# Neighbour rows picked by TensorE: two columns a tile in the first batch, one column in six tiles of each later batch

## The chip, the cores and the metric

One core of a Trainium2 chip runs the kernel. The metric is the time of one execution in device microseconds. Before the change it is 4249.43 us, the median of three runs (4246.7 to 4252.9).

## The reference

Two graph layers on 8 batches of 2048 nodes with 256 channels. `adj` is a 0/1 matrix of 2048 x 2048 for each batch.

```
# layer 0
h    = max(layernorm(x), 0)
pri  = -arange(N);  scores = where(adj != 0, pri, -inf)
vals, idx = top_k(scores, 25)               # the 25 lowest-numbered neighbours
feats = h[idx], -inf where there are fewer  # (N, 25, 256)
agg  = feats.max(over the 25);  agg = max(agg, 0) where degree <= 25
x1   = x + relu(concat(h, agg) @ W0 + b0)
# layer 1
h    = max(layernorm(x1), 0) @ W1
e    = leaky_relu(h@a1 [:, None] + h@a2 [None, :], 0.4)
att  = softmax(where(adj > 0, e, -1e20), axis=1)
out  = x1 + gelu(att @ h)
```

The part that the change touches is `h[idx]`: for each of 128 nodes of a tile, 25 rows of 256 fp32 values out of the batch's 2048.

## The kernel before

A batch is 16 tiles of 128 nodes; tile `v` of the program is `b * 16 + t`. Each engine has its own program, written out by hand, and they meet at semaphores. There is no planner: the order on an engine is the order of the code, and a wait holds everything behind it on its engine.

**Gathers (GpSimd, L433 to L458).** The normalised rows of a batch lie in DRAM in `table[tb]`. For each tile GpSimd issues 25 indirect DMAs; each takes one neighbour column of `idx` (128 indices) and brings 128 rows into a slot of `gb`. They come in two chunks of 13 and 12 (`CHUNKS`). Chunk `c` of the next tile may start when VectorE has reduced chunk `c` of this one (`maxed[c]`).

**A step (one tile `v`), VectorE, L1050 and on:** reduction over chunk 1 of tile `v` into `hl` (`chunk_max(o, 1, v, u)`, L836), scaling of the words, statistics of a pair of rows `xn` for the next batch (tiles 6 to 13), then `x1` (L1099), which waits for TensorE's `out0_done`; statistics, search of the 25 neighbours of tile `v + 3`, normaliser, and the reduction over chunk 0 of tile `v + 1`.

**TensorE, L1245 and on:** transposes of `hl` (L1253, wait for `maxed[1]` and `h_saved`), products with `w0` and the bias (L1257, L1258), an attention item `av` of the batch before (L1189, 8 products of 128x128 by 128x256), transposes of the signs of tile `v + 4` in two halves (L1165), transposes of `y1` (L1268), the word products (L1174 to L1178), the products with `w1` (L1275, L1277, called `h1` below), and a second `av`. In batch 0 there is no `av`.

**ScalarE** copies between PSUM and SBUF, and does signs, ReLU and exp. **Attention** of batch `b - 1` runs beside the tiles of batch `b`: in tiles 0 to 7 (first sweep) VectorE and ScalarE build the weights from `val`, `s1_all`, `edge`, `ps_n`, and TensorE uses one half of them; in tiles 8 to 15 (second sweep) the other half comes back from DRAM (`p_rest`) and VectorE has little of it. So in tiles 8 to 15 `val`, `s1_all` and `ps_n` lie idle, and in batch 0 they lie idle all along; there `h_all` still holds the rows of batch 0.

**SP** issues all other transfers, in one order (`step`, L322 to L370). At tile 15 of the last batch it loads `edge` 0 and 1 (L323), from which ScalarE makes `nbt` and its like (L667) for VectorE's early values, which stand ahead of the last tile's reduction on VectorE (L1057 to L1062).

Of the kernel before, what the change touches and what calls it, by code (L numbers as in the profile page):

```python
# [32 lines left out]
P = 128  # L33
# [36 lines left out]
def graph_layers(nc, x, adj, W0, b0, W1, a1, const_f, const_i, out):  # L70
    ctx = ExitStack()
    with ctx:
# [6 lines left out]
        def sem(name):  # L79
# [48 lines left out]
        top2 = sb("top2", [P, 32], fp32)  # L128
# [17 lines left out]
        edge = [sb(f"edge{u}", [P, 2, N], u8) for u in range(2)]  # L146
# [27 lines left out]
            "blocked_ready", "val_ready", "relu_ready", "relu_read", "leaky_ready", "exp_ready", "hz_ready", "av_done",  # L174
            "sweep_done", "gelu_done", "xo_in", "res_ready", "out_stored", "order")}
# [31 lines left out]


# [32 lines left out]
        def _(sp):  # L241
# [16 lines left out]
            def load_edge(bt_, t, u):  # L258

                sp.dma_start(edge[u][:, :, :], edges_t[bass.ds(bt_ * N + (t % 8) * 2 * P, 2 * P), :]  # L260
                             .rearrange("(k p) n -> p k n", p=P)).then_inc(edge_in[u], 16)
# [51 lines left out]
            def step(b, tb, t, n, a, l, e, w, last, new, old):  # L313
# [19 lines left out]
                if e:  # L333
# [127 lines left out]
        def _(act):  # L461
# [100 lines left out]

            def flush(f):
# [7 lines left out]
            def step(b, i, u, t, n, a, l, new, old, fl):  # L571
# [145 lines left out]
        def _(dve):  # L717
# [57 lines left out]
            def search(o, a, u, find_words, find_nodes):  # L775
# [23 lines left out]
                if find_nodes:  # L799
                    dve.wait_ge(order, nn)  # L800
                    nn = o.mark(V.max(top2[:, 0:8], nodes))
                for r in range(1, 4):
# [3 lines left out]
                    if find_nodes:  # L806
                        dve.wait_ge(order, nn)
                        nn = o.mark(V.match_replace(work, top2[:, 8 * r - 8:8 * r], nodes if r == 1 else work, 0.0))
# [6 lines left out]
                    if find_nodes:  # L815
                        dve.wait_ge(order, nn)
                        nn = o.mark(V.max(top2[:, 8 * r:8 * r + 8], work))
# [5 lines left out]
                if find_nodes:  # L823
                    dve.wait_ge(order, nn)
                    V.tensor_scalar(idx[u][:, :], top2[:, 0:KEEP], -1.0, float(N), ALU.mult, ALU.add
                                    ).then_inc(S["idx_ready"], 1)
# [11 lines left out]

            o = Order(order)
# [4 lines left out]
            dve.wait_ge(S["consts_in"], 16 * 3)  # L844
            V.tensor_copy(cb[:, :], val[1][:, 0:C_COLS]).then_inc(S["bf16_ready"], 1)
# [97 lines left out]
            def last_chunk_max(o, u):  # L943

                rows = go_last
                dve.wait_ge(gathered[1], LAST * 16 * CHUNKS[1] + SLOTS * 16)
# [3 lines left out]
                dve.wait_ge(last_gathered, 16 * (CHUNKS[1] - SLOTS))  # L950
# [13 lines left out]
            def early_value(o, j):  # L964

                dve.wait_ge(S["h_saved"], LAST)
                dve.wait_ge(S["blocked_ready"], (NB - 1) * TILES + j + 1)
# [84 lines left out]
            def step(o, b, i, u, t, n, words, nodes, l, g, new, old, fl):  # L1052
# [36 lines left out]
                if l:  # L1089
                    if n:  # L1090
# [4 lines left out]
                        n3 = o.mark(V.bn_stats(bn6[:, 1, :], xn[u][:, 1, :]))  # L1095
                    dve.wait_ge(S["out0_done"], v + 1)
# [59 lines left out]
        def _(pe):  # L1156
            T = nc.tensor

            def transpose_signs(a):
                pe.wait_ge(S["signed"], a + 1)  # L1160
                pe.wait_ge(S["words_read"], a)
                for half in range(2):
                    pe.wait_ge(S["edges_ready"], 2 * a + half)
                    for m in range(PAIRS):
                        ins = T.transpose(sgt[:, m * P:(m + 1) * P],  # L1165
                                          sg[:, (half * PAIRS + m) * P:(half * PAIRS + m + 1) * P], identb)
                    ins.then_inc(S["signs_transposed"], 1)
# [214 lines left out]
```

## Time and profile before

| | |
|---|---|
| median of 3 runs | 4249.43 us (4246.7 to 4252.9) |
| span of the profiled execution | 4235.3 us |
| around the span (median less span) | 14 us; the profiled execution's own time is not listed apart from its span |
| GpSimd busy | 3075.4 us (73%), 3205 instructions |
| VectorE busy | 3347.6 us (79%), 7214 instructions |
| TensorE busy | 2671.4 us (63%), mean granted clock 0.725 |
| ScalarE busy | 2009.5 us (47%), 2704 instructions |
| DMA | 860.12 MB, mean 203 GB/s |

No engine is near 100%, but the share of busy time leaves out how long GpSimd takes between two gathers: its busy share and the gap that the profile calls "issue" belong together. The kernel has stages: tiles 0 to 7 of a batch from the second on are heavy for VectorE (93 to 97% in stretches of 100 us), tiles 8 to 15 are light (62 to 71%), and batch 0 (the first 540 us) is lighter still for TensorE (39 to 42%). So each stage is read apart.

### The profile page before, as it was taken

Reading aid. Unit: us, or ns where it says so; the run is one execution under the profiler, and the core shown is the slowest. Engines: PE = TensorE matmul, PEld = TensorE weight load, DVE = VectorE, ACT = ScalarE, POOL = GpSimd, SP = SyncE. Lnnn points to the kernel's source line nnn. Section 1 sums busy time; section 2 is a strip of 40 time slices with the busy share of each in tenths; the row PEclk is TensorE's granted clock in tenths of the full one; section 3 lists DMA queues with packets and bytes.
Section 4 is the critical chain, followed back from the end, with each engine's and each line's share of the span. In section 5 each row is a group of like instructions: output and inputs, shape, how many; then the busy total and the mean of one; then the engine's idle time right before and its main releaser. Section 6 shows DMA issues by size and latency. Waiting matters only on the chain. (4 is left out here: it accounts for less than half of the span.)

```text
span 4235.3 us, 44096 instructions
## 1 busy us (share of the span) xinstructions
PE 2671.4 (63%) x13568; PEld 1983.7 (47%) x13568; DVE 3347.6 (79%) x7214; ACT 2009.5 (47%) x2704; POOL 3075.4 (73%) x3205
## 2 busy tenths in 40 slices
PE   3334346666666666666666766666666676666679
PEld 2222234455444544454444554445444554545458
DVE  5666679966898769986799867997679976898666
ACT  4223246632666326652366424664246632565236
POOL 5777777777777777777777777777777777777750
PEclk9655557777777776777776777777777777777789
DMA  6555556666666666667666666667667666666551
GB/s 218 166 161 180 175 180 214 216 217 211 212 221 209 226 217 195 221 210 230 215 197 216 216 226 202 212 210 229 214 204 232 200 223 218 210 220 201 178 164 54
DMA packets 412785, 860.12 MB, mean 203 GB/s; under 512 B 67331, under 2 KB 248454, under 8 KB 396166
## 3 DMA queue, kind: packets, MB, share of 16 engines
q0 software_dynamic: 153600, 419.64, 32.4%
q1 hardware_dynamic: 258950, 437.67, 30.4%
q8 instruction: 108, 1.77, 0.2%
q14 instruction: 127, 1.04, 0.1%
HBM read 714.43 MB, written 142.61 MB: 202 GB/s over the span
## 5 line engine op out<-in xcount | busy, mean ns | idle before, releaser
L454 POOL DMA_INDIRECT gb<-h_table,idx x3196 | 3070.0, 961 | 1017.7 <-issue 966.9
L1189 PE MATMUL ps_av<-hz,lk 128*128 128x256 f32 x3584 | 1075.1, 466 | 85.9 <-DVE hz L919 85.9
L836 DVE TENSOR_REDUCE hl<-gb 128x256 f32<-128x3328 f32 x127 | 734.2, 5781 | 359.1 <-DMA gb<-h_table,idx 359.1
L1189 PEld LDWEIGHTS ps_av<-hz,lk 128*128 128x128 f32 x3584 | 847.3, 243 | 309.1 <-issue 157.0
L836 DVE TENSOR_REDUCE gb<-gb 128x256 f32<-128x3328 f32 x128 | 748.2, 5845 | 5.3 <-DMA gb<-h_table,idx 5.3
L1253 PE MATMUL ps_l<-cf,hl 128*128 128x128 f32 x508 | 117.1, 374 | 659.7 <-issue 471.2
L1257 PE MATMUL ps_l<-w,hcat 128*128 128x256 f32 x1016 | 456.2, 626 | 85.7 <-ACT hcat L604 85.7
L604 ACT COPY hcat<-ps_l 128x512 f32<-128x512 f32 x127 | 74.4, 586 | 818.3 <-PE ps_l L1253 811.5
L471 ACT ACTIVATE sg<-ps_c 128x1024 bf16<-128x1024 bf16 x256 | 260.1, 1016 | 337.3 <-PE ps_c L1165 323.5
L1253 PEld LDWEIGHTS ps_l<-cf,hl 128*128 128x128 f32 x508 | 77.0, 189 | 706.1 <-issue 706.1
L1257 PEld LDWEIGHTS ps_l<-w,hcat 128*128 128x128 f32 x1016 | 306.6, 316 | 195.2 <-ACT hcat L604 129.5
L1165 PE MATMUL ps_c<-cb,sg 128*128 128x128 bf16 x2048 | 178.3, 237 | 301.0 <-ACT stage L474 270.0
L554 ACT ACTIVATE ps_n<-val,s2p 128x512 f32<-128x512 f32 x448 | 291.7, 685 | 159.0 <-DVE lk L908 158.8
L1099 DVE SCALAR_TENSOR_TENSOR x<-ps_l,xl 128x256 f32<-128x256 f32 x127 | 53.7, 422 | 336.3 <-PE ps_l L1258 336.3
L908 DVE SCALAR_TENSOR_TENSOR lk<-val,ps_n 128x512 f32<-128x512 f32 x448 | 288.6, 684 | 21.3 <-ACT ps_n L554 21.2
L1165 PEld LDWEIGHTS ps_c<-cb,sg 128*128 128x128 bf16 x2048 | 138.5, 106 | 351.1 <-ACT stage L474 293.4
L1275 PE MATMUL ps_l<-w,h1t 128*128 128x257 f32 x508 | 261.4, 669 | 42.0 <-ACT h1t L627 42.0
L882 DVE CUSTOM_DVE_ANT_0 val<-nbt,s_all 128x512 f32<-128x512 bf16 x448 | 283.5, 685 | 1.2 <-DVE s_all L936 1.0
L474 ACT ACTIVATE stage<-ps_c 128x1024 uint8<-128x1024 bf16 x256 | 260.0, 1016 | 0.0
L466 ACT ACTIVATE sg<-ad 128x2048 bf16<-128x2048 int32 x128 | 243.7, 1904 | 6.0 <-DMA ad<-in_adj 5.9
L560 ACT ACTIVATE lk<-lk,nb 128x2048 f32<-128x2048 f32 x112 | 223.6, 1997 | 5.3 <-DVE lk L908 5.3
L643 ACT COPY h_acc<-ps_l 128x257 f32<-128x257 f32 x128 | 47.9, 374 | 370.4 <-PE ps_l L1277 368.0
(171 smaller groups left out, 3696.1 us busy)
## 6 DMA issues: line engine op xcount, KB each, us to landing
ad<-in_adj SPq DMA_DIRECT2D x128, 1024.0 KB
p_rest<-lk SPq DMA_DIRECT2D x112, 512.0 KB, 3.5
lk<-p_rest SPq DMA_DIRECT2D x112, 512.0 KB
gb<-h_table,idx POOLq DMA_INDIRECT x3196
edges_t<-stage SPq DMA_DIRECT2D x32, 1024.0 KB, 7.0
edge<-edges_t SPq DMA_DIRECT2D x64, 512.0 KB, 6.8
xl<-in_x SPq DMA_DIRECT2D x128, 128.0 KB
hl<-h_table SPq DMA_DIRECT2D x128, 128.0 KB
```

The costliest lines, as they stand in the source:

```text
L454: pool.indirect_dma_start(gb[c][:, s + (c > 0), :], None, table[tb], bass.IndirectOffsetOnAxis(idx[u][:, k:k + 1], 0)).then_inc(gathered[c ...
L466: nc.scalar.activation(sg[:, :], ad[u][:, :], ACT.Sign).then_inc(S["signed"], 1)
L471: nc.scalar.activation(bits[:, tiles, :], sgt.rearrange("p (m n) -> p m n", n=P), ACT.Square).then_inc(S["bits_ready"], 1)
L474: nc.scalar.activation(stage[:, tiles, col:col + P], sgt.rearrange("p (m n) -> p m n", n=P), ACT.Relu).then_inc(S["edges_ready"], 1)
L554: nc.scalar.activation(ps_n[:, k % 2 * PIECE:(k % 2 + 1) * PIECE], val[jj][:, p:p + PIECE], ACT.Relu, scale=1 - SLOPE, bias=s2p[:, bass.ds ...
L836: V.tensor_reduce(dst, gb[c][:, :, :].rearrange("p k c -> p c k"), AX.X, ALU.max).then_inc(maxed[c], 1)
L882: ins = V.tensor_tensor_reduce(out=val[jj][:, p:p + PIECE], in0=nbt[:, p:p + PIECE], in1=s1_all[:, p:p + PIECE], scale=1.0, scalar=-3e38, ...
L908: ins = V.scalar_tensor_tensor(out=q[:, p:p + PIECE], in0=val[jj][:, p:p + PIECE], scalar=SLOPE, in1=ps_n[:, k % 2 * PIECE:(k % 2 + 1) * P ...
L1165: ins = T.transpose(sgt[:, m * P:(m + 1) * P], sg[:, (half * PAIRS + m) * P:(half * PAIRS + m + 1) * P], identb)
L1189: ins = T.matmul(ps_av[:, k * C:(k + 1) * C], lk[jj][:, k * P:(k + 1) * P], hz[jj][:, :], start=False, stop=False)
L1257: T.matmul(ps_l[:, 0:C], hcat[:, k, :], w0[:, k, :], start=k == 0, stop=False)
L1275: T.matmul(ps_l[:, 0:C + 1], h1t[:, k, :], w1[:, k, :], start=k == 0, stop=k == 1)
```

## The change

In batch 0, tiles 1 to 15 gather 23 columns instead of 25; in batches 1 to 7, tiles 10 to 15 gather 24. The rows for the left-out columns (the last ones of chunk 1) are made on the core. TensorE spreads a column of found keys over all partitions (`spread`: the column, broadcast, times the identity); VectorE compares that with a table of places into 16 matrices of 128x128 of zeros and ones (`one_hot`); TensorE multiplies these with the batch's 2048 rows in SBUF, 16 products added up in `ps_n` (`pick`); ScalarE copies the 256 or 512 columns into the slots of `gb` (`copy_picks`). In batch 0 the rows are those in `h_all`; in later batches SP loads them into `val` at tile 8, two transfers of 1 MB (128x8x256 fp32 each). The matrices lie in `s1_all` and, for a second column, in `edges`.

```
+        def picks(g):
+            if g < TILES:
+                return 2 if g else 0
+            return 1 if g % TILES >= 10 else 0
+        onehot = [s1_all[:, :], edges[:, :, :].rearrange("p u n -> p (u n)").bitcast(fp32)]
+        spread_keys = [ps_n[:, 512 + i * P:512 + (i + 1) * P] for i in range(2)]
+        picked_rows = [ps_n[:, i * C:(i + 1) * C] for i in range(2)]
 SP
                 if last and t == 15:
                     sp.wait_ge(S["edges_stored"], 16 * 4 * b + 16 * 5)
                     sp.wait_ge(S["blocked_ready"], b * 16)
+                    sp.wait_ge(S["picked"], picked_before(LAST + 1))
                     load_edge(b, 0, 0)
                     load_edge(b, 1, 1)
...
+                    if t == 15:
+                        sp.wait_ge(S["picked"], picked_before(b * TILES + TILES))
                     load_edge(eb, nt, nt % 2)
...
                 if old and not before and l:
                     store_p(it - 1, 1)
+                if new and t == 8 and picks_before((b + 1) * TILES) > picks_before(b * TILES):
+                    sp.wait_ge(S["leaky_ready"], b * TILES)
+                    for half in range(2):
+                        sp.dma_start(val[half][:, :].rearrange("p (k c) -> p k c", c=C),
+                                     table[tb][half * HALF:(half + 1) * HALF, :].rearrange("(k p) c -> p k c", p=P)
+                                     ).then_inc(S["rows_in"], 16)
 GpSimd
+            nc.gpsimd.iota(place[:, :], [[-P, TILES]], base=N, channel_multiplier=-1, ...)
-                        for s in range(n):
+                        for s in range(n - picks(g) if c else n):
 ScalarE
+            def copy_picks(g):
+                act.wait_ge(S["picked"], picked_before(g + 1))
+                act.wait_ge(maxed[1], g + 1)
+                nc.scalar.copy(pick_slots(g), ps_n[:, 0:picks(g) * C]).then_inc(S["picks_copied"], 1)
...
                 if a:
                     evacuate_signs(v + 4, (v + 4) % 8 * P, 1)
+                if v < LAST and picks(v + 1) == 1:
+                    copy_picks(v + 1)
...   # behind the copy of h1t:
+                if v < LAST and picks(v + 1) > 1:
+                    copy_picks(v + 1)
 VectorE
             def chunk_max(o, c, g, u=0):
-                dve.wait_ge(gathered[c], (g + 1) * (16 * CHUNKS[c]))
+                dve.wait_ge(gathered[c], 16 * gathers_before(c, g + 1))
+                if c and picks(g):
+                    dve.wait_ge(S["picks_copied"], picked_before(g + 1))
...
+            def one_hot(g, i):
+                dve.wait_ge(S["keys_spread"], picked_before(g + 1))
+                dve.wait_ge(S["picked"], picked_before(g))
+                V.tensor_tensor(onehot[i].rearrange("p (m n) -> p m n", n=P),
+                                spread_keys[i].unsqueeze(1).to_broadcast([P, TILES, P]),
+                                place[:, :].unsqueeze(2).to_broadcast([P, TILES, P]), ALU.is_equal
+                                ).then_inc(S["onehot_ready"], 1)
...   # in step, behind the statistics of xn and ahead of the wait for out0_done:
+                    if v < LAST:
+                        for k in range(picks(v + 1)):
+                            one_hot(v + 1, k)
 TensorE
+            def pick(g, i):
+                b = g // TILES
+                pe.wait_ge(S["onehot_ready"], picks_before(g) + i + 1)
+                if b:
+                    pe.wait_ge(S["rows_in"], 32 * b)
+                else:
+                    pe.wait_ge(S["hn_ready"], PAIRS)
+                pe.wait_ge(S["picks_copied"], picked_before(g))
+                for m in range(TILES):
+                    ins = T.matmul(picked_rows[i], onehot[i][:, m * P:(m + 1) * P], rows_of(b, m), start=m == 0, stop=m == TILES - 1)
+                if i == picks(g) - 1:
+                    ins.then_inc(S["picked"], 1)
...
+                spread(v + 1)
...
                 if a:
-                    transpose_signs(v + 4)
+                    transpose_signs(v + 4, 0)
+                if picks(v + 1) > 0:
+                    pick(v + 1, 0)
+                if a:
+                    transpose_signs(v + 4, 1)
                 if l:
                     pe.wait_ge(S["y1_ready"], v + 1)
...
+                if picks(v + 1) > 1:
+                    pick(v + 1, 1)
                 if a:
                     make_words(v + 4)
```

TensorE's program, one step of batch 0, before (`sg` are signs, `y` is `y1`):

```order
L1253 MATMUL ps_l<-cf,hl 128x128 x4
L1257 MATMUL ps_l<-w,hcat 128x256 x4
L1258 MATMUL ps_l<-bias,ones 128x256
L1165 MATMUL ps_c<-cb,sg 128x128 x16
L1268 MATMUL ps_l<-cf,y 128x128 x2
L1174 MATMUL ps_c<-cb,sg 128x16 x16
L1176 MATMUL ps_c<-cb 128x256
L1178 MATMUL ps_c<-cb,sg 128x16 x16
L1275 MATMUL ps_l<-w,h1t 128x257 x2
L1277 MATMUL ps_l<-h1t,wa 128x128 x2
```

The same step after the change (`top` the found keys, `s_all` and `edges` the 0/1 matrices, `h_all` the rows):

```order
L1249 MATMUL ps_n<-cf,top_1 128x128 x2
L1352 MATMUL ps_l<-cf,hl 128x128 x4
L1356 MATMUL ps_l<-w,hcat 128x256 x4
L1357 MATMUL ps_l<-bias,ones 128x256
L1237 MATMUL ps_c<-cb,sg 128x128 x8
L1263 MATMUL ps_n<-h_all,s_all 128x256 x16
L1237 MATMUL ps_c<-cb,sg 128x128 x8
L1371 MATMUL ps_l<-cf,y 128x128 x2
L1263 MATMUL ps_n<-h_all,edges 128x256 x16
L1272 MATMUL ps_c<-cb,sg 128x16 x16
L1274 MATMUL ps_c<-cb 128x256
L1276 MATMUL ps_c<-cb,sg 128x16 x16
```

The spreads stand ahead of the step, one pick between the two halves of the sign transposes, the other between the transposes of `y1` and the words; the `h1` products follow as before.

SP's program around tile 15 of the last batch, before, with the semaphores waited for:

```order
L363 DMA x_rows<-x_0 128x256 [waits stats_ready]
L260 DMA edge<-edges_t 128x2x2048 [waits blocked_ready,edges_stored]
L260 DMA edge<-edges_t 128x2x2048
L311 DMA lk<-p_rest 128x1024 [waits av_done,p_stored1]
L311 DMA lk<-p_rest 128x1024 [waits av_done,p_stored0]
```

And after:

```order
L401 DMA x_rows<-x_0 128x256 [waits stats_ready]
L295 DMA edges<-edges_t 128x2x2048 [waits picked,blocked_ready,edges_stored]
L295 DMA edges<-edges_t 128x2x2048
L346 DMA lk<-p_rest 128x1024 [waits av_done,p_stored1]
L346 DMA lk<-p_rest 128x1024 [waits av_done,p_stored0]
```

The order is the same; the first load of `edge` has one wait more, for the last pick, and the loads of `lk` stand behind it.

## Rows read from the trace of the kernel before

**Rows 1.** Waits of GpSimd: engine, line, waited for: us in total, times, longest us

```profile
POOL gb L454 <- issue: 966.9, 3159, 0.7
...
POOL gb L454 <- DVE gb L836: 20.8, 30, 2.1
```

**Rows 2.** Timeline of GpSimd, batch 1: start us, us, instruction, idle before and releaser

```profile
1000.06 0.95 POOL L454 DMA_INDIRECT gb<-h_table,idx  x1 [0.31 <-issue]
1001.32 0.95 POOL L454 DMA_INDIRECT gb<-h_table,idx  x1 [0.30 <-issue]
```

**Rows 3.** Timeline of VectorE: chunk 1 reductions, tiles 0, 15 (batch 0); 0, 8, 9, 14 (batch 2)

```profile
62.69 5.73 DVE L836 TENSOR_REDUCE hl<-gb 128x256 f32<-128x3328 f32 x1 [4.66 <-DMA gb<-h_table,idx]
...
532.93 5.72 DVE L836 TENSOR_REDUCE hl<-gb 128x256 f32<-128x3328 f32 x1 [4.07 <-DMA gb<-h_table,idx]
...
1072.01 5.72 DVE L836 TENSOR_REDUCE hl<-gb 128x256 f32<-128x3328 f32 x1 [5.90 <-DMA gb<-h_table,idx]
...
1334.16 5.84 DVE L836 TENSOR_REDUCE hl<-gb 128x256 f32<-128x3328 f32 x1
...
1362.27 5.83 DVE L836 TENSOR_REDUCE hl<-gb 128x256 f32<-128x3328 f32 x1 [2.35 <-DMA gb<-h_table,idx]
...
1519.09 5.78 DVE L836 TENSOR_REDUCE hl<-gb 128x256 f32<-128x3328 f32 x1 [3.36 <-DMA gb<-h_table,idx]
```

**Rows 4.** Groups by line: busy us, mean ns | idle before

```profile
L908 DVE SCALAR_TENSOR_TENSOR lk<-val,ps_n 128x512 f32<-128x512 f32 x448 | 288.6, 684 | 21.3 <-ACT ps_n L554 21.2
```

**Rows 5.** Timeline of VectorE and ScalarE, tile 9 of batch 0

```profile
344.82 5.72 DVE L836 TENSOR_REDUCE hl<-gb 128x256 f32<-128x3328 f32 x1 [4.27 <-DMA gb<-h_table,idx]
...
357.37 0.42 DVE L1099 SCALAR_TENSOR_TENSOR x<-ps_l,xl 128x256 f32<-128x256 f32 x1 [5.84 <-PE ps_l L1258]
...
365.30 0.60 ACT L619 ACTIVATE y<-x,nmr,rs 128x256 f32<-128x256 f32 x1 [4.52 <-DVE nmr L767]
```

**Rows 6.** Timeline of VectorE, tile 12 of batch 1

```profile
956.05 0.43 DVE L1094 BATCH_NORM_STATS2 bn<-xn 128x6 f32<-128x256 f32 x1 [3.16 <-DMA xn<-in_x]
```

**Rows 7.** Timeline of TensorE, SP's queue, ScalarE and VectorE, last two tiles

```profile
4079.82 0.38 PE L1268 MATMUL ps_l<-cf,y 128*128 128x128 f32 x2
...
4082.08 3.62 PE L1189 MATMUL ps_av<-hz,lk 128*128 128x256 f32 x16
...
4080.95 0.97 SPq L260 DMA_DIRECT2D edge<-edges_t  x2
...
4086.69 1.91 ACT L667 ACTIVATE nbt<-edge 128x2048 bf16<-128x2048 uint8 x1 [0.36 <-DVE gb L836]
...
4093.47 4.18 DVE L949 TENSOR_REDUCE ad<-gb 128x256 f32<-128x2304 f32 x1
```

**Rows 8.** Timeline of TensorE, tile 9 of batch 0

```profile
352.40 3.78 PE L1257 MATMUL ps_l<-w,hcat 128*128 128x256 f32 x8 [0.68 <-ACT hcat L604]
...
357.26 1.03 PE L1165 MATMUL ps_c<-cb,sg 128*128 128x128 bf16 x8
```

**Rows 9.** Windows of TensorE: window, us, busy (count), granted clock, DMA share, GB/s

```profile
300.00:400.00 100.00, 39.35 (x221) 0.53 0.56 174
...
964.00:966.00 2.00, 0.96 (x11) 1.00 0.59 117
```

**Rows 10.** Timeline of TensorE, tile 12 of batch 1

```profile
952.40 1.07 PE L1253 MATMUL ps_l<-cf,hl 128*128 128x128 f32 x4 [4.54 <-issue]
...
966.99 0.62 PE L1165 MATMUL ps_c<-cb,sg 128*128 128x128 bf16 x8 [2.03 <-ACT stage L474]
968.25 0.44 PE L1268 MATMUL ps_l<-cf,y 128*128 128x128 f32 x2 [0.64 <-ACT y L619]
...
971.44 2.06 PE L1275 MATMUL ps_l<-w,h1t 128*128 128x257 f32 x4
...
974.15 4.69 PE L1189 MATMUL ps_av<-hz,lk 128*128 128x256 f32 x16
```

**Rows 11.** DMA issues: transfer, queue, count, KB each, median us to landing

```profile
edge<-edges_t SPq DMA_DIRECT2D x64, 512.0 KB, 6.8
```

More of the change, by code:

```diff
@@ L127, in graph_layers @@
         cand2 = sb("cand2", [P, KEEP, WORD], fp32)
-        top2 = sb("top2", [P, 32], fp32)
+        top2 = [sb(f"top2_{u}", [P, 32], fp32) for u in range(2)]
+        place = sb("place", [P, TILES], fp32)
         idx = [sb(f"idx{u}", [P, KEEP], i32) for u in range(2)]
@@ L145, in graph_layers @@
         s2n = sb("s2n", [P, TILES], fp32)
-        edge = [sb(f"edge{u}", [P, 2, N], u8) for u in range(2)]
+        edges = sb("edges", [P, 2, 2 * N], u8)
+        edge = [edges[:, u, :].rearrange("p (k n) -> p k n", k=2) for u in range(2)]
         nbt = sb("nbt", [P, N], bf16)
@@ L205, in p_of, with picks_before, picked_before, gathers_before @@
             return stage[:, :, :].rearrange("p m n -> p (m n)").bitcast(fp32)[:, j % 2 * N:(j % 2 + 1) * N]
+        def picks(g):
+            if g < TILES:
+                return 2 if g else 0
+            return 1 if g % TILES >= 10 else 0
+        def picks_before(g):
+            return sum(picks(x) for x in range(g))
+        def picked_before(g):
+            return sum(picks(x) > 0 for x in range(g))
+        def gathers_before(c, g):
+            return CHUNKS[c] * g - (picks_before(g) if c else 0)
+        def rows_of(b, m):
+            return h_all[:, m, 0:C] if b == 0 else val[m // 8][:, m % 8 * C:(m % 8 + 1) * C]
+        onehot = [s1_all[:, :], edges[:, :, :].rearrange("p u n -> p (u n)").bitcast(fp32)]
+        spread_keys = [ps_n[:, 512 + i * P:512 + (i + 1) * P] for i in range(2)]
+        picked_rows = [ps_n[:, i * C:(i + 1) * C] for i in range(2)]
+        def pick_slots(g):
+            s = CHUNKS[1] - picks(g)
+            rows = go_last[:, s - SLOTS:CHUNKS[1] - SLOTS, :] if g == LAST else gb[1][:, s + 1:CHUNKS[1] + 1, :]
+            return rows.rearrange("p k c -> p (k c)")
         bn6_first = go[:, 0, 0:6 * TILES].rearrange("p (t s) -> p t s", s=6)
@@ L435, in _ @@
             nc.gpsimd.memset(zeros[:, :], 0.0).then_inc(S["zeros_ready"], 1)
+            nc.gpsimd.iota(place[:, :], [[-P, TILES]], base=N, channel_multiplier=-1,
+                           allow_small_or_imprecise_dtypes=True).then_inc(S["place_ready"], 1)
             pool.wait_ge(S["zrow_stored"], 32)
@@ L816, in search @@
                         dve.wait_ge(order, nn)
-                        nn = o.mark(V.max(top2[:, 8 * r:8 * r + 8], work))
+                        nn = o.mark(V.max(top2[u][:, 8 * r:8 * r + 8], work))
                 if find_words:
@@ L1157, in _, with transpose_signs, spread @@
             T = nc.tensor
-            def transpose_signs(a):
+            def transpose_signs(a, half):
                 pe.wait_ge(S["signed"], a + 1)
                 pe.wait_ge(S["words_read"], a)
[L1162 to L1167, printed above, removed]
+                pe.wait_ge(S["edges_ready"], 2 * a + half)
+                for m in range(PAIRS):
+                    ins = T.transpose(sgt[:, m * P:(m + 1) * P],
+                                      sg[:, (half * PAIRS + m) * P:(half * PAIRS + m + 1) * P], identb)
+                ins.then_inc(S["signs_transposed"], 1)
+            def spread(g):
+                for i in range(picks(g)):
+                    k = KEEP - picks(g) + i
+                    pe.wait_ge(S["idx_ready"], g + 1)
+                    pe.wait_ge(S["onehot_ready"], picks_before(g))
+                    if g >= TILES:
+                        pe.wait_ge(S["leaky_ready"], g // TILES * TILES)
+                    ins = T.matmul(spread_keys[i], top2[g % 2][:, k:k + 1].to_broadcast([P, P]), ident, start=True, stop=True)
+                    if i == picks(g) - 1:
+                        ins.then_inc(S["keys_spread"], 1)
+            def pick(g, i):
[8 more added lines that the diff above has]
+                    ins = T.matmul(picked_rows[i], onehot[i][:, m * P:(m + 1) * P], rows_of(b, m), start=m == 0, stop=m == TILES - 1)
+                if i == picks(g) - 1:
+                    ins.then_inc(S["picked"], 1)
             def make_words(a):
```

20 lines of the change are left out of this document (13 added, 7 removed).

## The prediction

> **What bounds the kernel now.** I read the waits first. GpSimd hardly ever waits for another engine: 966.9 us over 3159 gathers are its own issue time and only 20.8 us are waits for VectorE [rows 1]. Its timeline shows the beat: one gather starts 1.25 us after the other (1000.06, 1001.32) [rows 2]. A tile has 25 gathers, so 25 x 1.254 = 31.35 us. Then I looked at whether the tiles follow that beat. The reduction over the second chunk of tile 0 starts at 62.69 and that of tile 15 at 532.93: 470.2 / 15 = 31.35 us a tile [rows 3]. In batch 2, tiles 9 to 14 run from 1362.27 to 1519.09, 156.8 / 5 = 31.4 [rows 3]. In these two regions GpSimd sets the time. Tiles 0 to 8 of batch 2 (1072.01 to 1334.16) take 32.8 each [rows 3]: there the work of VectorE sets it, GpSimd runs ahead, and what is behind is made up at once afterwards (1334.16 to 1362.27, 28.1 us). The change takes gathers away exactly where GpSimd sets the time. So each removed gather is worth up to 1.254 us, as long as the loop of the other engines (reduction of tile v, TensorE's step, reduction of tile v+1) stays under the new beat: 23 gathers = 28.85 us in batch 0, 24 gathers = 30.1 us in tiles 10 to 15 later.
>
> **The change, part by part.**
>
> Gathers removed: 15 tiles x 2 = 30 in batch 0, 7 batches x 6 = 42 later. At 1.254 us that is 37.6 + 52.7 = 90.3 us, the most there is to win.
>
> VectorE's 0/1 matrices: no operation of 2048 elements from two sources with one in PSUM is in the trace; the nearest, L908 with 512 elements, takes 684 ns [rows 4]. Bounds: 684 ns if size cost nothing, 4 x 684 = 2.74 us if it is quite proportional. With about 0.15 us fixed I take 2.28 us. Two of them (4.6 us) stand in front of `x1`, which in batch 0 starts at 357.37 after 5.84 us of waiting for TensorE [rows 5]; so they cost nothing. If TensorE delivered 3 us earlier they would be late by under 2 us, and VectorE would be no later than it is now. In later tiles the one matrix comes behind the wait for `xn` (till 956.05 [rows 6]) and the two statistics of 0.43 us, and ends at 956.9 + 2.3 = 959.2; 952.4, where TensorE's step begins, plus the 6.8 us that `w0` and the rest take in the step above is 959.2 as well [rows 5, 10]: nothing.
>
> TensorE's picks: one pick is 16 products of 128x128 by 128x256 in fp32, the shape of `av`, which is 8 of them (x16 in the trace, since each counts twice). `av` at full clock takes 3.62 us [rows 7], so a pick takes 7.2 us. At half clock, eight such instructions take 3.78 us [rows 8], so 32 take 15.1. These are the two ends.
>
> Batch 0, loop of one tile. Time zero is the end of the reduction (344.82 + 5.72 = 350.54 [rows 5]). TensorE's transposes, `w0` products, bias and the first half of the sign transposes end at 358.3, that is at 7.8 [rows 8]. Pick 0 follows. `y1` is ready at 365.30 + 0.60 = 365.90, at 15.4 [rows 5]. With pick 0 at full clock: 7.8 + 7.2 + 0.6 (second half of the signs) + 0.4 (y1 transposes) = 16.0; pick 1 to 23.4; ScalarE's copy (0.6, with 0.3 of handing over) to 24.3; the reduction, which waits for it, 5.75: 30.1 us. This is the loop from one reduction's end to the next, and it is over GpSimd's 28.85. So in batch 0 the bound moves from GpSimd to this chain, and only 31.35 - 30.1 = 1.25 of 2.5 us a tile is won. Part of pick 0 at half clock adds up to 2 us and turns the gain into a loss; a front part that is itself at full clock takes off up to 3. I take 30.3: 15 x 1.05 = 16 us. Ends: 37.6 us gained (chain under 28.85) and 23 us lost (pick 0 at 10 us: 32.9).
>
> On the clock: in batch 0 the mean granted clock is 0.53 of full speed, that is nearly always the lower level, 1.2 GHz, while in a later tile it has risen to 1.00 behind the `w0` products and half of `av` [rows 9]. So the clock rises while dense products run, and pick 0, 16 products close behind `w0`, is a place where it can. The Trainium skill (TensorE: Matmul & The Clock Gate, "HAM oscillation — how this bites in real kernels") says that bursts of products which are parted by idle stretches start at the low clock every time. Section "Part 4: PE-mode transpose" adds that transposes do not count as work for the gate. By these two each pick 0 would start cold, behind the sign transposes; by the row of the later tile, where `av` comes directly behind `w0`, it would be warm. The trace agrees with the first rule so far as batch 0 goes (0.53); what a pick gets no run here shows yet.
>
> Later batches, tiles 10 to 15. TensorE's step runs from 952.40 to 974.15 + 4.69 = 978.84, 26.4 us, [rows 10] with 2.03 + 0.64 = 2.7 us of waiting in front of the second half of the signs and of `y1`, which the pick covers. 26.4 + 7.2 - 2.7 = 30.9. But then the products behind the pick run at full clock: the last `av` 3.62 instead of 4.69, and the `h1` products (971.44 to 974.15) half as long, 1.4 less: 28.4 us, under 30.1. ScalarE's copy follows some 23 us behind the reduction's end, and the next reduction starts 30.1 - 5.75 = 24.4 behind it. So GpSimd goes on setting the time, and a tile wins 1.25; without the gain of clock it wins 0.45. I take 1.2, for 41 tiles (the last is told apart below): 49 us. Ends: 51 and 18.
>
> Row loads: two of 1 MB a later batch, in SP's queue at tile 8 behind the second store of `p` and ahead of `h_table`, `xn` and `lk`. What waits for `xn` is VectorE, which already waits 3.16 us there [rows 6]. Loads of 0.5 MB land after 6.8 us [rows 11]. Bounds: nothing, or 4 x 6.8 = 27 us, of which VectorE's waits for gathers (2.35 to 3.36 us a tile [rows 3]) take some 10 in the next three or four tiles. Tile 8 and 9 are where the kernel runs at 28.1 us a tile and makes up time, so I take 0.4 us a batch: 3 us.
>
> The last tile: SP now waits for the last pick before it loads `edge` 0 and 1. Before, they were issued at 4080.95, `nbt` was made from them at 4086.69, and the last reduction began at 4093.47 [rows 7], late because of this very chain in VectorE's order. Tile 126's TensorE step holds the pick behind `av`, whose end is about 4079.8; 7.2 us later is 4087.0. Then 6.8 for the load: 4093.8 in place of 4086.7, so everything behind, `nbt`, the early values and the last reduction, is some 6 us later (7.1 less what the second load overlaps), and the gather saved in that tile earns nothing. Behind SP's wait stand three loads of `lk`, for which TensorE's next `av` wait. I take 6 us, ends 0 and 10.
>
> Start: the new iota stands on GpSimd in its first 29 us, in which it waits for the table: nothing.
>
> Sum: -16 - 49 + 3 + 6 = -56 us. The profiled execution has a span of 4235.3 us; the median is 4249.4, 14 us more, which lie outside the span and stay. So 4235.3 - 56 + 14 = **4193 us**.
>
> **The rivals.**
>
> (a) GpSimd stays the bound everywhere. For it: time was made up at 28.1 us a tile [rows 3], and TensorE's clock may rise for the front part too. Against: the two picks of batch 0 stand in series in the loop. Time: 4249.4 - 90.3 + 1.3 + 6 = 4166.
>
> (b) The clock rises late in pick 0. This is what the skill's two rules above make of it. Batch 0 then has 31.7 us a tile (pick 0 at 8.8 us), +5 us, and later tiles win 0.8, -33 us. With 3 + 6: 4230. For it: 0.53 in batch 0 [rows 9]. Against: pick 0 is itself dense.
>
> (c) Slower: the picks run at half clock to the end. Place: pick 0 and 1 in TensorE's step. From 10.2 us a pick in a later tile (28.4 + 3.0 = 31.4) or 8.4 us for pick 0 in batch 0 the tiles are slower than before. At 15.1 us the later tile takes 26.4 + 15.1 - 2.7 = 38.8, 41 x 7.4 = +303 us, and batch 0 7.8 + 15.1 + 1.4 + 15.1 + 0.9 + 5.75 = 46, 15 x 14.7 = +220: about 4780. Against: `av` in these tiles, half as long as a pick, ends at full clock [rows 9].
>
> (d) Slower by a little: the 2 MB of rows hold `xn` and the gathers back by more than the slack. It decides from 59 / 7 = 8.5 us a batch. At 17 us (27 less 10) a batch it costs 119 us in place of 3: 4309. Against: the spare time at tiles 8 and 9.
>
> **How the numbers follow.** Forecast 0.58 (its own range 4178 to 4212), (a) 0.16, (b) 0.17, (c) 0.03, (d) 0.06. The range 4163 to 4230 leaves out (c), (d) and the worst of (b). About 0.2% (8.5 us) tells a change from none. Faster: forecast, (a) and most of (b), 0.88; the same 0.04; slower (c), (d) and a rest of (b) with a longer batch 0, 0.08.
>
> **What would show it.** Batch 0's reductions at 30.3 us apart, waiting for ScalarE's copy and no more for gathers; waits of GpSimd for VectorE there. In tiles 10 to 15 30.1 to 30.3 us, still waiting for gathers. Picks of 7 to 9 us with the clock at 1.00 in their second half. The last reduction 6 us later behind tile 126 than now. Wrong, if picks take over 10 us, if tiles 10 to 15 wait for the copy, or if `xn` is waited for by more than 10 us in tile 9.

## The result, and the profile after

| | before | after |
|---|---|---|
| median on one chip | 4247.61 us (13 runs, 4233.79 to 4252.9) | 4257.75 us (13 runs, 4241.08 to 4266.83) |
| ratio | | 1.0026, 95% interval 1.0015 to 1.0037: slower |
| ratio, in a later session | | 1.0017, 1.0006 to 1.0028 |
| span of the profiled execution | 4235.3 us | 4239.3 us (its time 4241.08, the fastest of its 13) |
| TensorE's mean granted clock | 0.725 | 0.802 |
| gathers issued | 3200 | 3128 |

The forecast was 56 us faster (4193); the kernel became some 10 us slower, 0.3%, outside the interval. One execution of 11280 us is left out of all numbers below (of the second run of the kernel "the same, rows spread").

First the waits of the changed kernel (columns as in [rows 1]):

```profile
POOL gb L500 <- issue: 958.9, 3064, 6.2
DVE hl L894 <- DMA gb<-h_table,idx: 224.0, 64, 10.3
DVE bn L1164 <- DMA xn<-in_x: 170.7, 33, 10.2
...
POOL gb L500 <- DVE gb L894: 93.7, 57, 6.9
...
DVE hl L894 <- ACT gb L613: 42.7, 14, 4.4
```

GpSimd issues 72 gathers fewer, 90 us of its beat. But its waits for VectorE's reductions went from 20.8 us to 93.7, the longest from 2.1 to 6.9 [rows 1]. VectorE now waits 170.7 us for `xn`; before it was

```profile
DVE bn L1094 <- DMA xn<-in_x: 56.7, 24, 4.9
```

The reductions over chunk 1 of the changed kernel, tiles 0 and 15 (batch 0) and 9 and 14 (batch 2) as in [rows 3], and tile 126 (start, duration, instruction, idle before and releaser):

```profile
64.21 5.72 DVE L894 TENSOR_REDUCE hl<-gb 128x256 f32<-128x3328 f32 x1 [5.07 <-DMA gb<-h_table,idx]
...
520.68 5.77 DVE L894 TENSOR_REDUCE hl<-gb 128x256 f32<-128x3328 f32 x1 [2.98 <-ACT gb L613]
...
1355.28 5.74 DVE L894 TENSOR_REDUCE hl<-gb 128x256 f32<-128x3328 f32 x1 [5.26 <-DMA gb<-h_table,idx]
...
1513.36 5.81 DVE L894 TENSOR_REDUCE hl<-gb 128x256 f32<-128x3328 f32 x1 [1.49 <-DMA gb<-h_table,idx]
...
4056.79 5.72 DVE L894 TENSOR_REDUCE hl<-gb 128x256 f32<-128x3328 f32 x1 [8.27 <-DMA gb<-h_table,idx]
```

Tile 126 in the kernel before:

```profile
4064.34 5.73 DVE L836 TENSOR_REDUCE hl<-gb 128x256 f32<-128x3328 f32 x1 [7.21 <-DMA gb<-h_table,idx]
```

The last reduction of batch 0 waits 2.98 us for ScalarE's copy of the picks, not for a gather. Batch 0 ends 532.93 - 520.68 = 12.2 us earlier. In batch 2, tiles 9 to 14 take (1513.36 - 1355.28) / 5 = 31.6 us against 31.4: nothing won there. At tile 126 the lead is 4064.34 - 4056.79 = 7.6 us, and from there to the end the changed kernel takes 182.5 us, the one before 171.0. So in this execution: batch 0 -12, the later batches +5, the last stretch +11.

Why batch 0 wins less than its gathers: its tile 8 takes 35.5 us. Before, at that place (lines of ScalarE, SP's queue and VectorE):

```profile
309.78 1.09 ACT L492 ACTIVATE xn<-xn,nmr,rs 128x256 f32<-128x256 f32 x2
...
311.84 3.24 SPq L246 DMA_DIRECT2D xn<-in_x  x1
...
314.30 5.72 DVE L836 TENSOR_REDUCE hl<-gb 128x256 f32<-128x3328 f32 x1 [6.31 <-DMA gb<-h_table,idx]
...
320.27 0.41 DVE L1094 BATCH_NORM_STATS2 bn<-xn 128x6 f32<-128x256 f32 x1
...
326.85 0.42 DVE L1099 SCALAR_TENSOR_TENSOR x<-ps_l,xl 128x256 f32<-128x256 f32 x1 [5.83 <-PE ps_l L1258]
```

After:

```profile
299.13 5.78 DVE L894 TENSOR_REDUCE hl<-gb 128x256 f32<-128x3328 f32 x1 [2.99 <-ACT gb L613]
...
301.66 1.10 ACT L538 ACTIVATE xn<-xn,nmr,rs 128x256 f32<-128x256 f32 x2
302.78 0.38 SPq L286 DMA_DIRECT2D h_table<-xn  x1
...
303.25 0.41 SPq L330 DMA_DIRECT2D edges_t<-stage  x1
...
303.71 2.53 SPq L281 DMA_DIRECT2D xn<-in_x  x1
...
312.76 0.43 DVE L1164 BATCH_NORM_STATS2 bn<-xn 128x6 f32<-128x256 f32 x1 [7.51 <-DMA xn<-in_x]
...
315.62 2.28 DVE L901 TENSOR_TENSOR edges<-ps_n,place 128x2048 f32<-128x2048 f32 x1
...
317.82 0.41 DVE L1172 SCALAR_TENSOR_TENSOR x<-ps_l,xl 128x256 f32<-128x256 f32 x1
...
325.76 5.87 DVE L894 TENSOR_REDUCE gb<-gb 128x256 f32<-128x3328 f32 x1
...
332.38 0.94 POOL L500 DMA_INDIRECT gb<-h_table,idx  x1 [6.92 <-DVE gb L894]
```

Read both from the start of the reduction. Before, the previous pair was normalised 4.5 us ahead of it and `xn` issued 2.5 us ahead of it. After, the reduction waits for the copy of the picks, not for gathers, and starts earlier against the end of the step before: the normalising comes 2.5 us behind it, SP's store of `h_n` waits for that, and `xn`, queued behind the store, is issued 4.6 us behind it. VectorE waits 7.51 us; the two 0/1 matrices stand behind it; `x1` is at 18.7 in place of 12.6; the reduction over chunk 0 is late; and GpSimd, which may not start chunk 0 of the tile after next before that, stands for 6.92 us.

Tiles 7 to 13 of batch 0 all have this order now, with `xn` issued 4.1 to 4.6 us behind the reduction, but most lose less: in tiles 7, 9, 10, 11 and 13 VectorE waits 2.8 to 3.2 us for it. Tiles 8 and 12 (35.5 and 33.9 us) are the two in which the store of the edges, 1 MB, stands directly ahead of `xn` (303.25): there the statistics start 9.0 and 7.6 us behind the issue of `xn`, in tiles 9, 10, 11 and 13 4.8 to 5.1 us. That store stood there before the change too, but `xn` was issued early enough for it (320.27 waits for nothing). No run takes the store away.

In the later batches the same, with one wait more on SP. Batch 1, tile 10 (its pick is for tile 11):

```profile
872.62 4.77 PE L1287 MATMUL ps_av<-hz,lk 128*128 128x256 f32 x16
...
874.69 0.37 SPq L286 DMA_DIRECT2D h_table<-xn  x1
...
877.47 0.33 SPq L346 DMA_DIRECT2D lk<-p_rest  x1
...
877.85 1.26 SPq L281 DMA_DIRECT2D xn<-in_x  x1
...
885.81 0.43 DVE L1164 BATCH_NORM_STATS2 bn<-xn 128x6 f32<-128x256 f32 x1 [7.81 <-DMA xn<-in_x]
...
888.81 8.74 PE L1263 MATMUL ps_n<-val,s_all 128*128 128x256 f32 x32 [3.28 <-DVE s_all L901]
...
896.49 5.85 DVE L894 TENSOR_REDUCE gb<-gb 128x256 f32<-128x3328 f32 x1
...
903.09 0.94 POOL L500 DMA_INDIRECT gb<-h_table,idx  x1 [3.35 <-DVE gb L894]
```

TensorE's step, longer by the pick, ends with `av` at 877.4; SP's load of `p` waits for that, and `xn` stands behind it. The pick itself then waits 3.28 us for its matrix. The loop closes: a late pick makes the next `xn` late.

The last stretch, after (answers [rows 7]):

```profile
4069.23 5.68 PE L1287 MATMUL ps_av<-hz,lk 128*128 128x256 f32 x16
...
4074.75 7.07 PE L1263 MATMUL ps_n<-val,s_all 128*128 128x256 f32 x32
...
4081.91 0.88 SPq L295 DMA_DIRECT2D edges<-edges_t  x2
...
4087.85 0.37 ACT L641 COPY hcat<-ps_l 128x256 f32<-128x256 f32 x1 [3.13 <-PE ps_l L1396]
...
4088.12 1.91 ACT L723 ACTIVATE nbt<-edges 128x2048 bf16<-128x2048 uint8 x1
...
4095.01 4.17 DVE L1017 TENSOR_REDUCE ad<-gb 128x256 f32<-128x2304 f32 x1
```

The edges wait for the pick and the last reduction for the early values, as forecast; `nbt` comes directly behind ScalarE's copy of `hcat`. From the reduction of tile 126 the edges come at 25.1 us and the last reduction at 38.2, against 16.6 and 29.1 before: 9.1 of the 11.5 us.

### The profile page after: what moved, and what is told of

Read it like the earlier page. It is cut to its first block and busy times, and to the rows that moved or that the text cites. A ratio compares the mean times of both kernels' runs of the same rounds, so it can differ in the third digit from the quotient of the medians.

```text
span 4239.3 us, 49527 instructions
## 1 busy us (share of the span) xinstructions
PE 3010.7 (71%) x16016; PEld 2339.1 (55%) x16016; DVE 3508.4 (83%) x7286; ACT 2030.2 (48%) x2761; POOL 2999.4 (71%) x3134
## 5 line engine op out<-in xcount | busy, mean ns | idle before, releaser
L500 POOL DMA_INDIRECT gb<-h_table,idx x3125 | 2995.7, 959 | 1082.5 <-issue 958.9
L1287 PE MATMUL ps_av<-hz,lk 128*128 128x256 f32 x3584 | 1039.0, 454 | 91.5 <-DVE hz L987 91.3
L1287 PEld LDWEIGHTS ps_av<-hz,lk 128*128 128x128 f32 x3584 | 819.1, 235 | 301.1 <-issue 159.0
L1356 PE MATMUL ps_l<-w,hcat 128*128 128x256 f32 x1016 | 419.1, 584 | 85.8 <-ACT hcat L656 85.8
L1352 PE MATMUL ps_l<-cf,hl 128*128 128x128 f32 x508 | 104.2, 341 | 480.6 <-issue 402.1
L1356 PEld LDWEIGHTS ps_l<-w,hcat 128*128 128x128 f32 x1016 | 286.2, 295 | 181.9 <-ACT hcat L656 125.4
L1263 PE MATMUL ps_n<-val,s_all 128*128 128x256 f32 x1344 | 309.0, 389 | 24.7 <-DVE s_all L901 24.6
L1237 PE MATMUL ps_c<-cb,sg 128*128 128x128 bf16 x2048 | 165.5, 227 | 189.4 <-ACT stage L520 157.4
L1263 PEld LDWEIGHTS ps_n<-val,s_all 128*128 128x128 f32 x1344 | 258.8, 195 | 62.5 <-DVE s_all L901 27.1
L1380 PE MATMUL ps_l<-w,h1t 128*128 128x257 f32 x508 | 220.8, 578 | 42.5 <-ACT h1t L681 42.5
```

Source lines behind the costliest of these rows:

```text
L500: pool.indirect_dma_start(gb[c][:, s + (c > 0), :], None, table[tb], bass.IndirectOffsetOnAxis(idx[u][:, k:k + 1], 0)).then_inc(gathered[c ...
L1237: ins = T.transpose(sgt[:, m * P:(m + 1) * P], sg[:, (half * PAIRS + m) * P:(half * PAIRS + m + 1) * P], identb)
L1263: ins = T.matmul(picked_rows[i], onehot[i][:, m * P:(m + 1) * P], rows_of(b, m), start=m == 0, stop=m == TILES - 1)
L1287: ins = T.matmul(ps_av[:, k * C:(k + 1) * C], lk[jj][:, k * P:(k + 1) * P], hz[jj][:, :], start=False, stop=False)
L1356: T.matmul(ps_l[:, 0:C], hcat[:, k, :], w0[:, k, :], start=k == 0, stop=False)
```

## The experiments

All ratios are to the kernel before, run on the same chip in the same session, with 95% intervals; medians of kernels that ran in different sessions are compared by ratio only (the kernel before itself had medians from 4233 to 4248 us).

| kernel | median us | ratio |
|---|---|---|
| picks in batch 0 alone | 4220.35 | 0.9974 (0.9965 to 0.9983) |
| picks in later batches alone | 4264.16 | 1.0065 (1.0048 to 1.0082) |
| batch 0 picks, row loads kept, no later picks | 4235.02 | 1.0004 (0.9995 to 1.0013) |
| changed, no pick in the last tile | 4245.66 | 1.0026 (1.0013 to 1.0038) |
| changed, `xn` ahead of `p` | 4232.83 | 0.9993 (0.9979 to 1.0007) |
| changed, early `xn` | 4192.29 | 0.9892 (0.9874 to 0.991) |
| before, early `xn` | 4239.8 | 0.9991 (0.9982 to 1.0) |
| batch 0 picks, early `xn` | 4207.96 | 0.9914 (0.9901 to 0.9927) |
| early `xn`, no last pick | 4191.49; 4184.32 | 0.9881 (0.9867 to 0.9895); 0.9888 (0.9869 to 0.9907) |
| the same, few rows loaded | 4164.61 | 0.9834 (0.982 to 0.9847) |
| the same, rows spread | 4171.4; 4177.95 | 0.985 (0.9835 to 0.9864); 0.9872 (0.9855 to 0.9889) |
| rows spread, with the last pick | 4185.31 | 0.9886 (0.9874 to 0.9899) |

**Which part loses.** Only batch 0 picks:

```
             if g < TILES:
                 return 2 if g else 0
-            return 1 if g % TILES >= 10 else 0
+            return 0
```

> Batch 0 keeps its two picks a tile; the later batches pick nothing and load no rows, so the last tile gathers all 25 columns again. Theory A (three separate losses in the later batches: the loop through xn, the 2 MB of row loads, the last tile): what batch 0 won stays to the end, 12 to 13 us faster than the kernel before (ratio 0.997), batch 0 itself about 488 us of gathers against 502. Theory B (the tiles of the later batches even out whatever came before, because DMA or VectorE sets their time): within 4 us of the kernel before.

0.9974: 11 us won, and kept, as theory A had it. And only the later batches pick (`return 0` for batch 0):

> Only the later batches pick (with their row loads and the pick of the last tile), batch 0 gathers 25 columns, xn is loaded where the changed kernel loads it. Theory A (batch 0 and the later batches add up; the later ones lose more by row loads, late xn and the last tile than their 42 gathers bring): changed kernel 1.0022, batch 0 alone 0.9974, so 1.004 to 1.006, some 17 to 25 us slower than the kernel before. Rival F (the later batches are no worse by themselves; they only give back what batch 0 won, because a lead of GpSimd has no use behind it): 0.999 to 1.001.

1.0065, 28 us slower, more than either theory had. -11 + 28 = +17 against the +7 to +11 measured for both: the loss is all in the later batches and the last tile.

**The last tile.** `picks(g)` without `g == LAST`:

> The changed kernel without the pick of the very last tile, which gathers 25 columns again; SP's wait ahead of the edge loads is then for a pick long done. Theory A (the last tile lost 11.5 us, because the edge loads wait for its pick, and the copy and spread stand ahead of other work): the stretch from the reduction of tile 126 to the end goes from 182.5 back to 171 to 173 us, the kernel 9 to 11 us faster than the changed one, that is about even with the kernel before. Rival (the last stretch is longer since TensorE and VectorE are late there for other reasons): under 4 us won.

In its trace the last stretch is 171.3 us, as before the change. The median did not follow: 1.0026, with an interval of some 5 us to either side, while a gain of 11 us on the changed kernel would have brought it to 0.999 or 1.000. The changed kernel again:

> The changed kernel once more, beside the others on one chip. If the last pick costs 10 us and the chip of the run without it was a worse one for picks, its ratio there would have been 1.005, and here it stays at 1.0026 or rises. If the ratio is 1.0026 again with a stretch behind tile 126 of 182 us, the 11 us that the run without the last pick won in that stretch were lost in the tiles ahead of it by variation from run to run.

1.0017, with a last stretch of 182.8. The profiled executions of these kernels reach tile 126 at 4056.8, 4072.6 and 4085.0 us: the tiles ahead scatter by 28 us from one profiled execution to the other. And the changed kernel did not run in the session of the kernel without the last pick; one kernel's ratio moves by some 9 us from chip to chip (0.985 and 0.9872 below). So these runs don't settle what the last pick costs.

**The load of xn.** The main experiment: `xn` is issued one step earlier, behind the store of `x1`.

```
-                if n:
-                    m = (b + 1) * PAIRS + t - N_FIRST
-                    sp.wait_ge(hn_stored[u], (b + 1) * 64 + (t - N_FIRST) // 2 * 16)
-                    load_xn(m, xn[u][:, :, :], xn_in[u])
+                m = (b + 1) * PAIRS + t - N_FIRST
...
                     sp.dma_start(x1_dram[...], x1[u][:, :]).then_inc(x1_stored[u], 16)
+                if 0 <= t + 1 - N_FIRST < PAIRS and not last:
+                    sp.wait_ge(hn_stored[1 - u], (b + 1) * 64 + (t + 1 - N_FIRST) // 2 * 16)
+                    load_xn(m + 1, xn[1 - u][:, :, :], xn_in[1 - u])
```

> The changed kernel with the load of xn issued one step earlier on SP (behind the store of x1 in the step before, ahead of its store of h_n). Theory A (the pick makes TensorE's step longer, SP's load of p and its store of h_n wait for the end of that step, so xn, the 0/1 matrix behind it and the reduction over chunk 0 come late, and GpSimd waits for that reduction): VectorE's waits for xn fall from 171 us to under 40, GpSimd's waits for VectorE from 94 to under 60, 15 to 30 us faster than the changed kernel. Theory B (TensorE's step with the pick is itself the loop): waits for xn go, waits for TensorE come, within 5 us of the changed kernel. Theory C (the DMA engines are full when row loads and stores run together): within 5 us too, with the gathers landing as late as now.

0.9892 against 1.0026 and 1.0017: 53 to 57 us faster than the changed kernel, twice what was expected, and 46 us faster than the kernel before, where the forecast had 56. VectorE waits for `xn` no more (no such row is left), GpSimd's waits for VectorE are

```profile
POOL gb L499 <- DVE gb L893: 51.9, 48, 4.4
```

and tile 8 of batch 0 takes 28.0 us in place of 35.5: `xn` lies there when the statistics come,

```profile
298.37 5.81 DVE L893 TENSOR_REDUCE hl<-gb 128x256 f32<-128x3328 f32 x1 [3.88 <-ACT gb L612]
...
304.43 0.42 DVE L1163 BATCH_NORM_STATS2 bn<-xn 128x6 f32<-128x256 f32 x1
...
309.62 0.42 DVE L1171 SCALAR_TENSOR_TENSOR x<-ps_l,xl 128x256 f32<-128x256 f32 x1
...
326.34 5.79 DVE L893 TENSOR_REDUCE hl<-gb 128x256 f32<-128x3328 f32 x1 [2.98 <-ACT gb L612]
```

Is that a gain of the early `xn` alone? The same edit in the kernel before:

> The kernel before with xn loaded one step earlier and nothing else: no picks, no row loads. Theory A (the early xn pays because the picks had made xn late; without picks GpSimd's own beat hides the 57 us that VectorE waits for xn): at most 8 us faster, ratio 0.998 to 1.000. Rival D (the early xn is worth the same without any pick, and the picks themselves bring nothing): 40 to 55 us faster, ratio 0.987 to 0.990.

0.9991: 4 us. And with the picks of batch 0:

> Picks in batch 0 alone, with xn loaded one step earlier. Theory A: batch 0 takes 29.3 us a tile in place of 30.9, without the tiles of 34 and 35 us, and what it wins stays: 28 to 32 us faster than the kernel before, ratio 0.9925 to 0.9935. Rival D: 45 us or more. Rival E (what batch 0 wins is given back behind it): 13 us, as without the early xn.

0.9914, against 0.9974 without the early load: a little more than theory A had. Rivals D and E fall. Early `xn` is worth 4 us without picks, 0.9991 - 0.9914 = 0.0077 (33 us) is what the picks of batch 0 bring beside it, and another 0.0022 to 0.0064 (9 to 27 us) what those of the later batches bring, by the state of their row loads.

Which of SP's waits holds `xn`? `load_xn` ahead of `load_p(it - 1, 1)`, but still behind the store of the step before:

```
+                if n:
+                    m = (b + 1) * PAIRS + t - N_FIRST
+                    sp.wait_ge(hn_stored[u], ...)
+                    load_xn(m, xn[u][:, :, :], xn_in[u])
                 if old and before:
                     load_p(it - 1, 1)
...   # the same four lines are taken out behind it
```

> The changed kernel with the load of xn ahead of the load of p in the same step of SP, but still behind the store of h_n of the tile before. Theory J (the store of h_n, which waits for the end of ScalarE's step, holds xn; the load of p adds some 3 us in tiles 9 to 13 of the later batches alone): batch 0 as in the changed kernel, tiles of 34 to 35 us included, 5 to 15 us faster in all, ratio 0.998 to 1.001. Rival K (the load of p is what matters in the later batches): 25 to 35 us faster, ratio 0.993 to 0.996.

0.9993, as theory J had it. Waits for `xn` are

```profile
DVE bn L1163 <- DMA xn<-in_x: 104.5, 26, 8.7
```

and batch 0 still has its tiles of 35.6 and 33.9 us. So of the 53 to 57 us some 10 to 14 hang on the load of `p`, and the greater part on what still stands ahead of `xn` here and no longer with the early load. In batch 0 that is the store of `h_n`, and in tiles 8 and 12 the store of the edges as well; in the later batches it is other stores too and, for tile 9, the row loads. No run takes these apart.

**The row loads.** Without the picks they serve (VectorE waits for them at the next batch):

```
-            return 1 if g % TILES >= 10 else 0
+            return 0
...
-                if new and t == 8 and picks_before(...) > picks_before(...):
+                if new and t == 8:
```

> Batch 0 keeps its picks; the later batches pick nothing, but the two row loads of 1 MB at tile 8 stay (their rows are not used). To be compared with the kernel that picks in batch 0 alone. Theory A (the row loads hold the gathers and xn back while time is being made up at tiles 8 and 9): 3 to 4 us a batch, 20 to 28 us in all slower than that kernel. Rival (the slack at tiles 8 and 9 hides the loads, as the prediction had it): under 5 us.

1.0004 against 0.9974: 0.003, that is 12.7 us, between theory and rival. Tile 8 takes 32.2 us in place of 28.4 and tile 9 gives back 3.1 (29.2 for 32.3), means of seven batches. That is 0.7 us a batch, 5 us of the 12.7; where the rest arises is not told apart. With early `xn` and without the last pick:

> Early xn and no pick in the very last tile, the rest as changed. Theory A (the last tile's pick holds the edge loads): the stretch behind the reduction of tile 126 falls from 177.5 to 171 to 173 us, 5 to 10 us faster than with the early xn alone, ratio 0.987 to 0.988. Rival (the run without the last pick showed no gain in its median, so the last tile doesn't set it): ratio 0.989 as with the early xn alone.

0.9881, and 0.9888 in a second run: not told apart from 0.9892. Then the loads cut to 2 x 128 KB (`val[half][:, 0:C]`), and the loads in eight pieces of 256 KB, issued between SP's other transfers of tile 8:

```
+                        sp.dma_start(val[p // 4][:, p % 4 * 2 * C:(p % 4 + 1) * 2 * C]..., table[tb][p * 2 * P:(p + 1) * 2 * P, :]...)
```

> Early xn, no pick in the last tile, and of the 2 MB only 2 x 128 KB loaded (the other rows are left out, so the picked values of later batches are not the reference's; the work of the engines is the same). The price of the row loads by themselves: theory A 10 to 15 us faster than with all rows; rival G (bytes hidden) under 3 us. Tile 8 should take 28.5 us again under A.

> Early xn, no pick in the last tile, and the 2 MB of rows loaded as eight transfers of 256 KB spread over tile 8 and the start of tile 9 in place of two of 1 MB in one place. Theory A (the burst delays the landing of the gathers: tile 8 takes 32 us in place of 28.5, of which tile 9 gives back some; loads alone cost 12.7 us a run): 6 to 13 us faster than the same kernel with two loads. Rival G (the bytes count, not the burst; or the loads are hidden once xn is early): within 3 us of it.

Few rows: 0.9834 against 0.9888 on that chip, 23 us, more than theory A's 15; tile 8 takes 29.6 us. Spread: 0.985 on the same chip, and 0.9872 on another. Against the two loads 16 us are won on the one chip where both ran; across chips it is as little as 4, within the intervals. The transfers, changed kernel, then spread (count, KB, median us to landing):

```profile
val<-h_table SPq DMA_DIRECT2D x14, 1024.0 KB, 10.1
```

```profile
val<-h_table SPq DMA_DIRECT2D x56, 256.0 KB, 5.4
```

This kernel is 54 to 64 us faster than the kernel before. Its batches 3, 4, 5 and 7 take GpSimd 500.5 to 501.2 us for 394 gathers (394 x 1.254 = 494.1 by the beat), the other later ones 502.9 to 511.0. At last the same with the pick of the last tile:

> Early xn and the row loads spread, and the pick of the last tile as in the changed kernel. Theory A (the last pick costs in the time what the trace shows): 6 to 11 us slower than the same without that pick (4171 us there, ratio 0.985), so 0.9865 to 0.9876. Rival H (the last pick is free, since another chain of the last stretch is as late): ratio 0.984 to 0.986.

0.9886 against 0.9872 beside it: within the intervals; against 0.985 of the other chip it would be 15 us. Its last stretch is 177.6 us against 174.8 and 175.8. What the last pick costs in the time stays open between nothing and some 11 us.

## Why the prediction was wrong

- **GpSimd's beat as the bound, gathers at 1.254 us: right.** With `xn` early, tiles 13 and 14 of the later batches take 30.0 us on average, the new beat (24 x 1.254 = 30.1); tiles 10 to 14 take 30.7.
- **The price of the new operations: right.** A 0/1 matrix takes 2275 ns (forecast 2.28), a pick 7.1 us where TensorE is at the upper level (forecast 7.2):

```profile
L901 DVE TENSOR_TENSOR s_all<-ps_n,place 128x2048 f32<-128x2048 f32 x57 | 129.7, 2275 | 0.0
L1263 PE MATMUL ps_n<-h_all,s_all 128*128 128x256 f32 x480 | 116.9, 404 | 5.7 <-DVE s_all L901 5.7
L1263 PE MATMUL ps_n<-h_all,edges 128*128 128x256 f32 x480 | 106.3, 379 | 0.0
```

Fifteen first picks of batch 0 took 116.9 / 15 = 7.8 us on average: nine took 7.1 us at a granted clock of 1.00 all along, six took 8.6 to 9.1, and these started at 0.50. The second picks took 7.1, all at 1.00. TensorE's granted clock in this stretch of batch 0 rose from 0.53 [rows 9] to 0.86, so mostly the level of 2.4 GHz:

```profile
300.00:400.00 100.00, 75.22 (x434) 0.86 0.52 164
```

By the Trainium skill's rule (TensorE: Matmul & The Clock Gate, "HAM oscillation — how this bites in real kernels") bursts of products parted by idle stretches start at the low clock; the trace agrees for six of the fifteen first picks and for none of the second ones. Rival (c) falls by the same trace: no pick took over 10 us. Rival (b) had pick 0 at 8.8 us, and that is what those six show; its tile of 31.7 us did not come (30.2 us, see batch 0 below).

- **"so they cost nothing" for the matrices, and with it "So GpSimd goes on setting the time, and a tile wins 1.25": this is the step that failed.** I took the arrival of `xn` from the trace before ([rows 6], 956.05) as a time that stays where it is, and put the matrix behind it. But `xn` is issued by SP behind the store of `h_n`, which waits for the end of ScalarE's step, and behind `p`, which waits for the end of TensorE's. The change lengthens these steps and shortens the time from reduction to reduction, so against the reduction `xn` moved back, by 5 to 7 us in batch 0 and on average by 1 to 5 in tiles 10 to 13 of the later batches. I also left out the second loop, from the reduction over chunk 0 to GpSimd: its waits were all of 2.1 us at most [rows 1], and I never worked out how much slack stood behind them. Forecast for tiles 10 to 15: -49 us; measured: the later batches alone, last tile and loads included, +28 instead of -40. Issuing `xn` early, and changing nothing else, brings back 53 to 57 of the 66 us between forecast and result.
- **Batch 0, 30.3 us a tile: right only in the sum.** The profile has 30.5 (93.15 to 520.68 in 14 tiles), but of tiles of 28 to 31 and two of 35.5 and 33.9. With early `xn` they take 29.3 us on average, and from tile 1 on go two ways: about 28.0 us where pick 0 runs at 1.00 from its start, about 30.2 where it starts at 0.50. Pick 0 of tiles 8 and 9 there:

```profile
309.97 7.14 PE L1262 MATMUL ps_n<-h_all,s_all 128*128 128x256 f32 x32
...
339.63 8.57 PE L1262 MATMUL ps_n<-h_all,s_all 128*128 128x256 f32 x32
```

  They start 11.6 and 13.3 us behind the start of the reduction, that is 5.8 and 7.5 behind its end, where I had 7.8. The `w0` products ahead of them are near the lower level in both (granted clock 0.58 and 0.50): in one tile the clock has risen by their end, in the other within pick 0. So "a front part that is itself at full clock" holds for its end at most. Fourteen of the fifteen reductions wait for ScalarE's copy, so the bound moved to the chain, as forecast, and not as rival (a) had it. (In my sum pick 1 ends at 23.2 by its own terms, not at 23.4.)
- **Row loads, 3 us: mis-sized.** 13 us by themselves, 23 us where the rest is at its beat. Rival (d) had `xn` and the gathers held back by the bytes, and in part that is on record: behind the row loads, in tile 9 of the later batches, `xn` takes 9.4 us from issue to landing in place of 4.5, means of six batches. The early load, which leaves the bytes but puts the `xn` of tile 9 ahead of them, wins two to four times as much.
- **Last tile, 6 us: 11.5 in the trace,** unresolved in the time. I counted from TensorE's order; in the trace the `av` ahead of the pick took 5.68 us (4069.23) in place of 3.72, and `nbt` stands behind a copy of `hcat`. Nor did `nbt` wait for the edges before: its row in [rows 7] names VectorE's reduction as what came last.
- **14 us outside the span: wrong.** The changed kernel's execution of 4241.08 us has a span of 4239.3, so 1.8 lie outside. The rest was the profiled execution being faster than the median. It changes no difference.
- The sign to watch was nearly named ("if `xn` is waited for by more than 10 us in tile 9"): the longest wait was 10.2 us, in tile 13; in tile 9 it was 8.0. The chance of 0.08 for slower was too low, since each rival varied a price, and none the place of a transfer in its queue.
- **A term that I did not have:** stops of GpSimd in the middle of its gathers, which come with the picks of the later batches. They are in the last section; their cause stays open.

## What to carry to other kernels

When a change shortens the loop of one engine and lengthens the steps of others, every in-order DMA queue behind them moves too: write down for each transfer that somebody waits for what stands ahead of it in its queue, and what that waits for, before taking its arrival from the old trace. A slack that the old bound covered (here that of GpSimd's second wait, which was 2.1 us long at most) has to be worked out, not read off as "hardly ever waits". Then try the cheap repair with the change: the load one step earlier was worth 4 us alone and over 50 with it.

## What the runs showed that was not expected

In each of the eleven traces of kernels that pick in both parts GpSimd stood still, with no releaser in the profile, at two gathers of the program, number 1052 and 2628 counted from 0 (the same place in batches 2 and 6): 2.9 to 6.4 us each, 7 to 12 us a run. Here the first, changed kernel:

```profile
1400.73 0.95 POOL L500 DMA_INDIRECT gb<-h_table,idx  x1 [0.30 <-issue]
1407.62 0.94 POOL L500 DMA_INDIRECT gb<-h_table,idx  x1 [5.95 <-issue]
```

These were not the only ones. Stops of 1.5 to 4.5 us came at six more places in some of these runs (number 842 in eight of them); all eight places lie in the middle of a chunk, where GpSimd's program has no wait. With picks in the later batches alone there were five, of 2.3 to 7.3 us, 21 us in all; in the kernels without picks in the later batches none was longer than 1.7 us. They go with longer batches: in the changed kernel batches 2 and 6, which have the stops, take GpSimd 518.8 and 516.5 us, the other later ones 498.5 to 511.5. So a part of what the later batches lose is probably theirs; no run takes them out, and the cause was not found.
